# Feed-forward stage: Strassen's form applied twice to the second layer, with tiles of 1024 tokens

**Profiler page.** One profiled execution on the slowest core, in us unless ns is written; L12 is line 12 of the kernel. 1 busy time (PEld: TensorE's weight loads), 2 busy tenths in 40 slices (PEclk: granted clock), 3 DMA queues, 4 the chain that ended last, 5 costly groups with the idle time before them and its releaser, 6 DMA issues.

```text
span 3033.9 us, 58040 instructions; the slowest of 8 cores (3016.2 to 3034.4 us)
## 1 busy us (share of the span) xinstructions
PE 2933.7 (97%) x22445; PEld 2183.9 (72%) x22472; DVE 1270.2 (42%) x2579; ACT 898.2 (30%) x1188; POOL 246.4 (8%) x324
## 2 busy tenths in 40 slices
PE   6999989999999999999999999999999999999997
PEld 3433434468886788688868886888688868886883
DVE  6478988873326212611351234124412432152213
ACT  6458979864212111201221121112111301030110
POOL 7212212211100000000000000000000000000000
PEclk8889999999999999999999999999999999999999
DMA  9566999847745644564456446544654474446442
GB/s 290 178 219 207 238 235 261 257 148 230 244 131 177 225 151 133 179 224 153 130 187 216 150 132 197 206 153 130 222 184 149 138 241 155 153 140 229 154 150 107
DMA packets 203082, 561.67 MB, mean 185 GB/s; under 512 B 54336, under 2 KB 56384, under 8 KB 199232
## 3 DMA queue, kind: packets, MB, share of 16 engines
q1 hardware_dynamic: 163808, 414.30, 43.7%
q0 software_dynamic: 35840, 132.14, 13.2%
q10 hardware_dynamic: 3168, 11.54, 1.3%
HBM read 463.52 MB, written 85.98 MB: 181 GB/s over the span
## 4 chain that ended last, share of the span: by engine, by line
PE 87%; DMA 5%; DVE 3%; issue 2%; ACT 2%; SPq 1%; ACTq 0%; DVEq 0%; POOL 0%; POOLq 0%
PE pd L816 65%; PE pd L794 13%; PE pd L682 6%; PE pd L737 1%; DMA xring<-x_extra 1%; SPq L485 1%; DMA xn_dram<-xn_t 1%; DMA xn_f<-xn_dram 1%; PE pd L713 1%; DVE stats L1052 1%; PE pd L598 1%; DMA raw<-kraw 0%; DVE tern L1087 0%; ACT xn_t L861 0%; ACT xn_x L861 0%
## 5 line engine op out<-in xcount | busy, mean ns | idle before, releaser
L816 PE MATMUL pd<-r0P,ring 128*128 128x256 f16 x14336 | 1566.3, 273 | 0.0
L816 PEld LDWEIGHTS pd<-r0P,ring 128*128 128x128 fp8e4 x14336 | 1402.7, 98 | 164.0
L1005 ACT ACTIVATE snap<-pd,s_scales 128x512 f32<-128x512 f32 x384 | 263.5, 687 | 1461.6 <-PE pd L816 1459.5
L1358 DVE SCALAR_TENSOR_TENSOR r1P<-pd,s_scales,snap 128x512 f16<-128x512 f32 x128 | 96.1, 751 | 906.9 <-ACT snap L1005 627.1
L794 PE MATMUL pd<-ring,r1P 128*128 128x512 fp8e4 x1792 | 390.5, 381 | 5.1 <-DVE r1P L1375 5.1
L794 PEld LDWEIGHTS pd<-ring,r1P 128*128 128x128 f16 x1792 | 175.9, 98 | 216.9 <-issue 8.7
L1358 DVE SCALAR_TENSOR_TENSOR b<-pd,s_scales,snap 128x512 f16<-128x512 f32 x128 | 96.1, 751 | 393.6 <-PE pd L816 389.8
L816 PE MATMUL pd<-xn_b,ring 128*128 128x256 f16 x2048 | 235.7, 273 | 0.0
L816 PEld LDWEIGHTS pd<-xn_b,ring 128*128 128x128 fp8e4 x2048 | 200.4, 98 | 23.8
L873 ACT ACTIVATE w8s<-sums,s_scales 128x3072 fp8e4<-128x3072 uint8 x96 | 187.3, 2008 | 17.3 <-DVE sums L1113 15.2
L816 PE MATMUL pd<-xtP,ring 128*128 128x256 f16 x1536 | 183.4, 272 | 7.2 <-ACT snap L1005 7.1
(11 more groups left out here) (156 smaller groups left out, 1966.6 us busy)
## 6 DMA issues: line engine op xcount, KB each, us to landing
ring<-w1c SPq DMA_DIRECT2D x448, 512.0 KB, 3.4
ring<-w0c SPq DMA_DIRECT2D x224, 256.0 KB, 2.6
ring<-w2c SPq DMA_DIRECT2D x112, 512.0 KB, 4.1
raw<-kraw POOLq DMA_DIRECT2D x56, 512.0 KB, 6.9
xring<-x_extra SPq DMA_DIRECT2D x32, 512.0 KB, 7.4
w1c<-w8s POOLq DMA_DIRECT2D x32, 512.0 KB, 7.2
xa<-x_own POOLq DMA_DIRECT2D x32, 512.0 KB, 14.2
out<-xa POOLq DMA_DIRECT2D x32, 512.0 KB, 7.5
```

Of the source, the lines that this page charges most:

```text
L816: mm = te.matmul(bank[:, mi * 256:(mi + 1) * 256], ring[n % RING][:, at:at + 128], rhs, start=(opens and kt == 0 and mi == 0), stop=(close ...
L1005: sc.activation(snap[i][q][:], banks[0][q], AF.Copy, scale=scale).then_inc(s_snap, 1)
L1358: v.scalar_tensor_tensor(dst[q], banks[bk][q], scale, snap[si][q][:], op0=OP.mult, op1=OP.add).then_inc(done, 1)
```

**Old kernel.**

- time, median of 3: 3045.21 us (3039.45 to 3547.14)
- span of the profiled execution, slowest core: 3033.9 us (all cores 3016.2 to 3034.4)
- TensorE matmul busy: 2933.7 us, 97%
- VectorE busy: 1270.2 us, 42%
- ScalarE busy: 898.2 us, 30%
- GpSimd busy: 246.4 us, 8%
- chain that ended last: TensorE 87%, DMA 5%, VectorE 3%
- data moved: 561.67 MB, mean 185 GB/s

**Task.**

```python
def ffn(x, k0, k1, k2, s0, s1, s2):          # weights are +1 or -1
    h = concatenate([x, -x], axis=-1)        # 2 x 1024 inputs
    h = relu(s0 * (h @ pm1(k0))) * 2         # -> 4096
    h = relu(s1 * (h @ pm1(k1))) * 2         # -> 4096
    return s2 * (h @ pm1(k2))                # -> 1024

xn = layernorm(x)                            # x: (4, 8192, 1024)
out = x + attn(xn) + ffn(xn)                 # attn: projections, FFT, cumulative sum, inverse FFT
```

**Change tried.** The second layer of the last three quarters of the tokens uses Strassen's form twice: an outer form of seven products, each of which is computed by an inner form of seven. The tile is 1024 tokens in all three layers, so there are four tiles. The first tile keeps the single form ("single"), and meanwhile VectorE and GpSimd make the second-level sums of the weights (`w1d`). In the other tiles ("double") the inner sums of activations are made by GpSimd (`quarters`) a round ahead, and VectorE gathers the four corners of the outer form in float32 accumulators (`round_double`). The clamped blocks go to HBM (`r1d`), and the last layer reads them back and forms its sums from them (`operand`). The ring has four buffers. What is left out below: buffer addresses, semaphores, the order of waits, stores and loads on GpSimd, and the first layer's rounds, which do what they did.

```diff
...
+NT = 4
+STEPS = {t: [(0, 0), (0, 1), (1, 0), (1, 1)] for t in range(NT)}
+STEPS[NT - 1] = [(0, 0), (1, 0), (0, 1), (1, 1)]
...
+def _stage(kind, t):
+    ROUND0[(kind, t)] = len(ROUNDS)
+    if kind in ("first", "single"):
+        ROUNDS.extend((kind, t, i, None) for i in range(8))
+    elif kind == "double":
+        ROUNDS.extend((kind, t, g, p) for g in range(2) for p in OUTER)
+    else:
+        ROUNDS.extend((kind, t, n, None) for n in range(4))
+for _t in range(NT):
+    _stage("first", _t)
+    if _t:
+        _stage("last", _t - 1)
+    _stage("double" if _t else "single", _t)
+_stage("last", NT - 1)
+N_ROUND = len(ROUNDS)
...
+FINAL = {"P2": (0, 0), "P4": (1, 0), "P5": (1, 1), "P3": (0, 1)}
+INNER = ((0, 0), (1, 1), (1, 0), (0, 1))
...
+RING = 4
...
+    w1d = nc.dram_tensor("w1d", [2, 7, 4, 128, 2 * 8 * 256], F8, kind="Internal")
+    r1d = nc.dram_tensor("r1d", [NT, 2, 2, 128, 4 * 8 * 256], F16, kind="Internal")
...
+        def slot_double(outer, prod, q, bank, w):
+            for mi in range(2):
+                for kt in range(8):
+                    at = q * 2048 + kt * 256 + mi * 128
+                    if prod in jit:
+                        rhs = jit[prod][:, kt * 256:(kt + 1) * 256]
+                    else:
+                        k, th = {"P1": (0, 0), "P2": (1, 0), "P3": (1, 1)}[prod]
+                        rhs = r0[outer][k][:, kt * 512 + th * 256:kt * 512 + (th + 1) * 256]
+                    mm = te.matmul(bank[:, mi * 256:(mi + 1) * 256], w[:, at:at + 128], rhs,
+                                   start=(prod in OPENS and kt == 0 and mi == 0),
+                                   stop=(prod in ("P4", "P2", "P3") and kt == 7 and mi == 1),
+                                   skip_group_check=True)
+            mm.then_inc(s_step, 1)
...
+        def slot_last(b, prod, q, bank, w):
+            o = op_tile(b, prod)
+            for kt in range(8):
+                at = kt * 256 + q * 128
+                mm = te.matmul(bank, o[:, at:at + 128], w[:, kt * 512:(kt + 1) * 512],
+                               start=(prod in OPENS and kt == 0), stop=(prod in ("P4", "P2", "P3") and kt == 7),
+                               skip_group_check=True)
+            mm.then_inc(s_step, 1)
...
+SECOND = [(g, p, q) for g in range(2) for p in OUTER for q in range(2)]
+SECOND_SPOTS, _u = {}, 0
+for _r in range(10, 16):
+    for _i, _n in ((0, 3), (1, 1), (3, 2)):
+        SECOND_SPOTS[(_r, _i)] = range(_u, min(_u + _n, len(SECOND)))
+        _u = min(_u + _n, len(SECOND))
+assert _u == len(SECOND)
...
+        def second(u):
+            b = u % 2
+            a11, a12, a21, a22 = (din[b][:, i * 2048:(i + 1) * 2048] for i in range(4))
+            s1, s2, s4 = d_a[b][:, 0:2048], d_a[b][:, 2048:4096], d_b[b][:, 2048:4096]
+            v.wait_ge(s_dl[b], 16 * (u // 2 + 1))
+            if u >= 2:
+                v.wait_ge(s_da[b], 16 * (u // 2))
+                v.wait_ge(s_db[b], 16 * (u // 2))
+            own(v.tensor_tensor(s1, a21, a22, op=OP.add, saturate=False))
+            v.wait_ge(s_dve, nv)
+            v.tensor_tensor(s2, s1, a11, op=OP.subtract, saturate=False).then_inc(s_s12, 1)
+            v.wait_ge(s_s12, u + 1)
+            v.tensor_tensor(s4, a12, s2, op=OP.subtract, saturate=False).then_inc(s_s4, 1)
...
+        def operand(t, n, part):
+            b = op_buf(t, n)
+            r = ROUND0[("last", t)] + n
+            done = 4 * (4 * t + n)
+            if part == "P5":
+                v.wait_ge(s_ol[b], 16 * (ops_before(t, n, b) + 1))
+                op = v.tensor_sub(op_tile(b, "P5"), op_tile(b, "P5"), op_tile(b, "P1"))
+            elif part == "P6":
+                v.wait_ge(s_op, done + 1)
+                op = v.tensor_sub(op_tile(b, "P6"), op_tile(b, "P3"), op_tile(b, "P5"))
+            elif part == "P7":
+                v.wait_ge(s_op, done + 2)
+                on_corner(r, "P1", 1)
+                op = v.tensor_sub(op_tile(b, "P7"), op_tile(b, "P6"), op_tile(b, "P1"))
+            else:
+                on_corner(r, "P2", 1)
+                op = v.tensor_sub(op_tile(b, "P4"), op_tile(b, "P2"), op_tile(b, "P6"))
+            op.then_inc(s_op, 1)
...
+        def add_attention(t, job):
+            a, i = job // 4, job % 4
+            x = xa_of(t, a, i)
+            o, pt = xa[x], part_b[job % 2]
+            at = 8 * t + 4 * (i // 2) + 2 * a + i % 2
+            v.wait_ge(s_bx[x], 16 * (loads_before(t, a, x) + 1))
+            v.wait_ge(s_pr[job % 2], 16 * (4 * t + job // 2 + 1))
+            v.wait_ge(s_dve, nv)
+            for h in range(2):
+                own(v.scalar_tensor_tensor(o[:, h * 512:(h + 1) * 512], pt[:, 0:512], inv[:, at:at + 1],
+                                           o[:, h * 512:(h + 1) * 512], op0=OP.mult, op1=OP.add))
+            v.wait_ge(s_dve, nv)
+            own(v.scalar_tensor_tensor(o[:, 0:512], pt[:, 512:1024], inv[:, at:at + 1], o[:, 0:512],
+                                       op0=OP.mult, op1=OP.add))
+            own(v.scalar_tensor_tensor(o[:, 512:1024], pt[:, 512:1024], ninv[:, at:at + 1], o[:, 512:1024],
+                                       op0=OP.mult, op1=OP.add))
+            v.wait_ge(s_dve, nv)
+            v.wait_ge(s_dve, nv - 1)
...
+        def round_single(r):
+            scale = s_scales[:, 4:5]
+            for i, (si, bk, prod_, done, j) in enumerate(((0, 1, "P2", s_c11, 0), (2, 2, "P5", s_c22, 1),
+                                                          (1, 2, "P3", s_c12, 3))):
+                n = BLOCK0[r] + j
+                o = on_stage(n)[:].rearrange("p (a m c) -> p a m c", a=2, m=2)
+                for q in range(2):
+                    on_corner(r, prod_, q)
+                    on_snap(r, si, q)
+                    v.scalar_tensor_tensor(o[:, :, q], banks[bk][q].rearrange("p (a c) -> p a c", a=2), scale,
+                                           snap[si][q][:].rearrange("p (a c) -> p a c", a=2),
+                                           op0=OP.mult, op1=OP.add).then_inc(done, 1)
+                rectify(n, done, r)
+                spot(r, i)
+                if i == 0 and r == ROUND0[("first", 1)] - 1:
+                    sums_of_xn(1)
+            spot(r, 3)
...
+        def round_double(r, t, g, p):
+            scale = s_scales[:, 4:5]
...
+            nxt = after(t, g, p)
...
+            def gather(c, si, done, q):
+                on_snap(r, si, q)
+                s, va, wa = snap[si][q], v_acc[c][q], w_acc[c][q]
+                v.wait_ge(done, 2 * r)
+                if p in FINAL and p != "P5":
+                    own(v.tensor_tensor(s[:], s[:], acc[c][q][:], op=OP.add))
+                elif p == "P6":
+                    own(v.tensor_tensor(va[:], va[:], s[:], op=OP.add))
+                elif p == "P7":
+                    own(v.tensor_tensor(wa[:], va[:], s[:], op=OP.add))
+                return nv
+            def settle(c, si, bk, prod_, done, q, since):
+                bank, s, va, wa = banks[bk][q], snap[si][q], v_acc[c][q], w_acc[c][q]
+                on_corner(r, prod_, q)
+                v.wait_ge(s_dve, since)
+                if p == "P1":
+                    v.scalar_tensor_tensor(va[:], bank, scale, s[:], op0=OP.mult, op1=OP.add).then_inc(done, 1)
+                elif p == "P6":
+                    v.scalar_tensor_tensor(va[:], bank, scale, va[:], op0=OP.mult, op1=OP.add).then_inc(done, 1)
+                elif p == "P7":
+                    v.scalar_tensor_tensor(wa[:], bank, scale, wa[:], op0=OP.mult, op1=OP.add).then_inc(done, 1)
+                elif p == "P5":
+                    o = stage_tile(n + INNER.index(c))
+                    own(v.scalar_tensor_tensor(s[:], bank, scale, s[:], op0=OP.mult, op1=OP.add))
+                    v.wait_ge(s_dve, nv)
+                    own(v.tensor_tensor(o[:, q * 512:(q + 1) * 512], s[:], wa[:], op=OP.add))
+                    v.wait_ge(s_dve, nv)
+                    v.tensor_tensor(va[:], va[:], s[:], op=OP.add).then_inc(done, 1)
+                else:
+                    o = stage_tile(n + INNER.index(c))
+                    v.scalar_tensor_tensor(o[:, q * 512:(q + 1) * 512], bank, scale, s[:],
+                                           op0=OP.mult, op1=OP.add).then_inc(done, 1)
+            def corner(q):
+                bank, va, wa = banks[0][q], v_acc[(1, 0)][q], w_acc[(1, 0)][q]
+                on_corner(r, "P4", q)
+                v.wait_ge(s_c21a, corners(r)[0])
+                v.wait_ge(s_c21v, corners(r)[1])
+                if p == "P6":
+                    v.scalar_tensor_tensor(va[:], bank, scale, va[:], op0=OP.mult, op1=OP.add).then_inc(s_c21v, 1)
+                elif p == "P7":
+                    v.scalar_tensor_tensor(wa[:], bank, scale, va[:], op0=OP.mult, op1=OP.add).then_inc(s_c21v, 1)
+                else:
+                    o = stage_tile(n + 2)[:, q * 512:(q + 1) * 512]
```

(222 more changed lines are left out.)

709 lines of the change are left out of this document (437 added, 272 removed).

**Predicted.** The prediction took TensorE to bound the feed-forward part, so that only fewer matmuls or new waits could move the end. It summed 3045 - 147 saved + 30 of stalls to about 2926 us, range 2895 to 2990.

**After the run.** New time over old: 1.0429, so slower.

The changed kernel took 3171.38 us (median of 5, 3151.89 to 3336.17) where the kernel before took 3039.45 us: ratio 1.0429, 95% interval 1.0388 to 1.047. It is slower by 132 us. The comparison leaves out executions in which the cores of one die ran at a lower granted clock than the others; the upper ends of the ranges come from those.

The account below looks back on a forecast made before the run.

Parts of the forecast that it names:

- The saving: Second layer: three quarters of the tokens lose one matmul in eight of 1566.3 us, 147 us saved, all on the path.
- what is added runs beside TensorE: Double rounds of 24.4 us: GpSimd's sums at 17.4 us and VectorE's heaviest round at 18.8 us both fit, with little room.
- The rival of the forecast: Double rounds: GpSimd sums take twice 4.4 us beside busy VectorE, 42 rounds lose about 440 us, near 3340 us; slower: 0.06.
- The allowance for stalls: Whole kernel: 30 us added for stalls at the weight sums, in the last layers and at the end.
- Weight sums: While second-level weight sums are made: VectorE's 84 operations take 100 to 250 us, some rounds may stall, 15 us allowed.
- Last-layer stages: Last layers: loads and stores average about 270 GB/s, near the 289 GB/s that took 93% of the engines; 5 us allowed.
- The end: End of the kernel: the last blocks go through HBM with nothing to cover them; 10 us allowed.

**Why the prediction was wrong.**

**The saving was right.** The forecast took 147 us off the second layer, one matmul in eight for three quarters of the tokens. In a kernel that differs only in that most of GpSimd's sums cover a sixteenth of their elements ("cut short" below), the first two double stages (the doubled second layer of a tile) took 342.5 and 343.2 us, the 342.6 us that 3136 matmuls at 109 ns need; two tiles of the kernel before needed 391.6 us (3584 matmuls) for the same tokens.

**The step that failed is "what is added runs beside TensorE".** The forecast priced GpSimd (17.4 us) and VectorE (18.8 us) each by itself against a round of 24.4 us and concluded that both fit. The single prices were near: a GpSimd sum took 4.05 to 4.31 us where 4.4 us was forecast. But the two do not run side by side. While a GpSimd sum of two SBUF tiles ran, VectorE's sums of two SBUF tiles and its clamps of an SBUF tile did not proceed: a gather (a float32 sum of two SBUF tiles) of 0.69 us took up to 3.69 us in the round shown and ended 0.55 us after GpSimd's instruction, and a clamp of 0.43 us took 8.05 us, through two GpSimd sums on end. The gather stands before the taking of a bank that TensorE needs two products later, and TensorE lost 1.48 us by it in a typical round and 70.3 us in waits for VectorE over the double stages. With GpSimd's sums cut short and every VectorE instruction kept, none of these waits was left.

The Trainium skill says this on the page "SBUF — State Buffer", section "Who interferes with whom": VectorE instructions with two SBUF inputs contend with a GpSimd instruction that reads SBUF, and one-source ones in the modes that use both ports contend with GpSimd too, where whoever issues first holds the ports for its whole instruction. The trace agrees, by the ends above, except that a clamp also waited for a second GpSimd sum that started 3.7 us after it. The page also says that a VectorE instruction with at most one SBUF input outside those modes is not held up; the trace agrees again: 129 operations of the last three tiles on a PSUM bank and one SBUF tile that began during a GpSimd sum took 0.74 to 0.75 us, as the others did.

**This is the main cause of the measured outcome.** Its price by stage is what the stages gave back when GpSimd's sums were cut short (single and double) or its activation sums were moved to VectorE (last layer, at whose end GpSimd starts the next tile's sums): 34 us in the single stage (the second layer of the first tile, beside which the weight sums are made), 34 + 34 + 27 = 95 us in the double stages, and 9 + 10 + 12 = 31 us in the last-layer stages of the first three tiles, 160 us together. That is more than the 147 us saved. The 160 us are added up from two kernels, neither of which shows the whole: giving the activation sums to VectorE, the busier engine, took the kernel from 3171.4 to 3067.4 us, and with GpSimd's sums cut short it was 3033.5 us.

**The rival of the forecast had the direction reversed.** It feared that GpSimd would slow down beside VectorE. GpSimd's sums kept means of 4.05 to 4.31 us, and VectorE paid. (The 3340 us given for this case are 3045 - 147 + 440, without the 30 us of stalls.)

**The allowance for stalls was mis-sized in every term.** It was 30 us. The changed stages, with the conflict in them, are about 290 us longer than their matmuls: 88 us in the single stage, 34 + 34 + 31 = 99 us in the double stages, 103 us in the four last-layer stages. 290 - 147 = 143 us, near the 132 us measured.
- Weight sums: 15 us allowed, 88 us measured. One of three VectorE operations took 5.79 us and not 2.29 us beside GpSimd (34 us of the stage). Another 29 us came back when VectorE's own sums were cut short. Of the 26 us then left, 21.9 us were waits of TensorE for a bank that VectorE had not yet taken, while VectorE waited 167 us in that stage for loads of 1 MB. Sums and loads delay the taking of a bank because up to three weight sums, of three operations each, stand between one bank and the next in VectorE's program. What the loads alone cost was not tried.
- Last-layer stages: 5 us allowed for them all, about 25 us measured in each. With the activation sums on VectorE the first three still took 111 to 113 us, against 97.6 us of matmuls. Cutting a reload of x, which waits for its buffer to be stored, to 64 of 1024 columns gave back 13 us over three stages. What the rest divides into was not tried; in the trace TensorE waits there for banks that VectorE holds back for loads, and for the ring of weights.
- The end: 10 us allowed for the way of the last blocks through HBM, 28 us measured in the final stage, 12.2 us of it one wait behind loads that GpSimd issues only after the last blocks have been stored.

**Slower matmuls took part of it.** After waits the granted clock fell. In the first last-layer stage it was 1.00 up to a wait of TensorE of 10.1 us for a bank, 0.80 in the 25 us with that wait and behind it, and 0.84 in the 22 us left; the means were 0.92 over the single stage, 0.98 in the double stages and 0.93 in the last-layer stages, where stretches of the same layers before had 1.00. The matmuls were busy about 9 us longer in the single stage than at the rates of the kernel before (399.8 and 390.5 us), about 23 us in the double stages and about 17 us in the last-layer stages. So about 50 of the 290 us are not waits themselves but what followed them, an estimate from the busy times. With the activation sums on VectorE the first double stage was back at 1.00 and 343.2 us.

Without the conflict the change would have been worth little as it stands: 3171 - 160 is about 3011 us, 1% under the kernel before, an estimate from the stages above; no run shows it. With the activation sums on VectorE and the weight sums cut short on both engines, 2990.8 us was measured, in a kernel that leaves that work out.

**What to carry to other kernels.**

Before work is handed to GpSimd, list what VectorE does in the same stretch and by which operands: sums of two SBUF tiles and clamps in SBUF stood still here for as long as GpSimd's sum lasted, while operations on a PSUM bank and one SBUF tile went on. A budget by engine is not enough when two engines exclude each other; add their times for such pairs, or keep the work on VectorE, where a 16-bit sum of 2048 elements took 1.22 us and not 4.1 us. The waits of the single stage suggest one thing more, which was not tried: work that fills an engine's gaps should stand between the taking of one bank and the next only in pieces shorter than the slack there.

**What the runs showed of the hardware.**

- What VectorE waits for depends on the operation. Float32 sums of two SBUF tiles got in between two GpSimd sums, also where the second of these started at once after the first (18 times), and that one then took about 4.5 us and not 4.05. A clamp that started beside two GpSimd sums on end waited for both, in all 21 cases, 8.05 us mostly. What decides it is not shown. Below is the end of the first last-layer stage; the two sums at 1429.50 took 8.99 us, and 1.28 us in the same place when VectorE made the activation sums. TensorE waited there 2.18 and 5.57 us, waits that the same stage does not have when these sums are on VectorE.

```profile
1428.65 4.84 POOL L1927 TENSOR_TENSOR jitP<-r0P,jitP 128x2048 f16<-128x2048 f16 x1
...
1429.50 8.99 DVE L1772 TENSOR_TENSOR xa<-xa,snap 128x512 f32<-128x512 f32 x2
...
1433.45 4.49 POOL L1929 TENSOR_TENSOR jitP<-r0P,r0P 128x2048 f16<-128x2048 f16 x1
...
1437.90 4.50 POOL L1932 TENSOR_TENSOR jitP<-r0P,jitP 128x2048 f16<-128x2048 f16 x1
```

- It goes both ways: a GpSimd weight sum that started 0.9 us before the end of a VectorE one took 4.58 us, and the same sum 3.84 us where VectorE's ended 0.1 us after its start (timeline of the single stage; start us, length us).

```profile
873.42 2.28 DVE L1532 TENSOR_TENSOR da<-din 128x2048 fp8e4<-128x2048 fp8e4 x1
...
874.81 4.58 POOL L1951 TENSOR_TENSOR db<-din 128x2048 fp8e4<-128x2048 fp8e4 x1
...
875.81 5.73 DVE L1534 TENSOR_TENSOR da<-da,din 128x2048 fp8e4<-128x2048 fp8e4 x1
...
883.85 2.28 DVE L1532 TENSOR_TENSOR da<-din 128x2048 fp8e4<-128x2048 fp8e4 x1
...
886.01 3.84 POOL L1951 TENSOR_TENSOR db<-din 128x2048 fp8e4<-128x2048 fp8e4 x1
```

- On 8-bit data a VectorE sum of 2048 elements takes 2.29 us, on 16-bit data 1.22 us: the narrower type has the slower sum. The Trainium skill, page "VectorE: DVE Perf Modes", section "What auto-detection actually checks", ties the double rate of a two-input sum to tensors that are all 16-bit; the trace agrees, with 2.29 and 1.22 us.
